# Turning all four groups of a unit's probabilities before the first values matmul, and alternating the values matmuls over four quadrants

## The chip, the cores and the metric

The kernel runs on one core of one Trainium2 chip. The metric is the device time in microseconds (us) of one execution. Engines are named as in the profile: PE is TensorE (its matmuls), PEld its weight loads, DVE is VectorE, ACT is ScalarE, POOL is GpSimd, SP is SyncE, which here only starts transfers.

## The reference

The input x has 4 sequences of 512 tokens with 128 features. Two layers follow each other, each of the form x = x + s(norm x) * silu(g(norm x)). In the first, s is a recurrence over the 512 tokens, state = tanh(p_t + state), and g is a small attention and eight experts. In the second, s is an attention in which each token's 16 heads attend to one another, and g is a feed-forward network that is chosen per sequence. The change lies in this attention alone:

```python
q, k, v = jnp.split(qkv, 3, axis=-1)          # 16 heads of 64 for each token
k = k + pos_enc[None, :, None, :]
attn = softmax(einsum('blhd,blgd->blhg', q, k) / scale)   # 16 x 16 for each token
out = einsum('blhg,blgd->blhd', attn, v)
return out.reshape(Bq, Lq, 16 * 64) @ w_out + b_out
```

## The kernel before

The second layer's attention is done in eight **units** of 256 tokens (0 to 7). A unit is two halves j of 128 tokens. Four tokens with their 16 heads are one block of 64 rows, so that a matmul of 64 x 64 does the scores or the values of four tokens at once; scores between different tokens are masked. A unit's blocks are dealt over j, over two rounds r and over `top`, the upper or lower 64 partitions. A pair (r, j) is a group, so each unit has four groups of 16 values matmuls.

PE's program is written out by hand, in order. For each unit u it has: the projections for unit u + 1 (`project_v`, L829; `project_heads` for q and k, L809), the turning of the probabilities (`turn_probs`, L870), the values (`values`, L889), the scores of unit u + 1 (`scores`, masks at L849 and products at L858), and the output projection of unit u (`attention_out`, L900). A matmul of float32 shows in the trace as two records, here called passes; a transpose or a matmul of bfloat16 shows as one. So the 64 values matmuls of a unit are 128 passes, in groups of 32, and its 16 transposes are 16.

What stands between them: POOL spreads a group's probabilities into `pex` (`spread_probs`, L575). PE turns a group with four transposes into a PSUM bank, `TR[j]`, which is bank 3 or 4. ACT copies that bank into `ptT[:, j]` (`turned_copy`, L1138) and raises `tcopy`. `values(u, r, j)` waits for it and writes columns j * 64 onwards of `O[r][top]`, that is banks 1 and 2 in round 0 and 5 and 6 in round 1. It raises `pvd`. When both j of a round are done, ACT copies the two banks out (`o_copy`, L1129). The scores of the next unit wait for the copies of round 0, since they write banks 1 and 2; `attention_out` waits for all four copies. Since there are only two banks TR and two buffers ptT, the turning of round 1 waits for the copies of round 0, and its copies wait for the values of round 0. Banks 5 and 6 are also two of the four in which q and k are projected (`RING`); `q_free` and `k_free` count the copies that empty them.

The steps of the recurrence (DVE add at L1742, ACT tanh at L1200) run through units 0 to 3: both engines' other work is put between the steps by a table of steps and a budget, so that `turned_copy` and `o_copy` of a unit come no earlier than at certain steps. In unit 3 the recurrence ends (its last step begins at 348.3 us), and units 4 to 7 have none. Unit 4 is followed by the feed-forward network.

SP stores and reloads v between units: `v_load(u + 1)` (L403) starts 8 transfers of 128 KB, some 11 us after the unit's `project_v`. PE's own instructions reach it over DMA queue q8.

## Time and profile before

| | |
|---|---|
| runs | 475.94, 470.70, 475.57 us; median 475.57 us |
| profiled execution | 476.2 us, of it a span of 474.4 us |
| mean granted clock of TensorE | 0.948 |
| PE busy | 399.2 us, 84% of the span, 5364 passes |
| DVE, ACT, POOL busy | 288.3, 224.3, 159.6 us |
| units 1, 2, 3 last (from one project_v to the next) | 26.1, 26.1, 26.4 us |

The 1.8 us between the span and the profiled execution's time lie outside the trace. Matmuls overlap, so a stretch of PE is read by its length from first start to the next stretch's start, not by busy time. "Issue" as the releaser of a wait means that the engine waited for nothing that the profile shows.

### The profile page before, as it was taken

To read this page: it belongs to the slowest core of one execution; us is meant where nothing else is said; L and a number is where in the kernel's file an instruction comes from. 1 tells how busy PE (TensorE), PEld (TensorE's weight loads), DVE (VectorE), ACT (ScalarE), POOL (GpSimd) and SP (SyncE) were. 2 spreads that over 40 slices of the span, in tenths; PEclk is the share of its full clock that TensorE was granted. 3 is DMA by queue.
4 is the path that set the end of the run, shared out by engine and by line. 5 is a ranking of instruction groups with operands and counts; after the bars stand their busy time and mean duration, and the time that the engine had idled before them with its cause. 6 is when DMAs were issued, how large, how long until landed. Compare 5 with 4: busy or idle time off the path is not lost.

```text
span 474.4 us, 13523 instructions
## 1 busy us (share of the span) xinstructions
PE 399.2 (84%) x5364; PEld 299.1 (63%) x5364; DVE 288.3 (61%) x1125; ACT 224.3 (47%) x908; POOL 159.6 (34%) x201
## 2 busy tenths in 40 slices
PE   3666299997896999999787799999899889969975
PEld 1225267664575676677656668687788756768865
DVE  2685758777546655568767777665757225717271
ACT  1333464547443655456447437474633532622512
POOL 4197713162401844034401404360324400320650
PEclk9956789999897999999899999999999999999989
DMA  7910000000000000000025537153443630371611
GB/s 207 396 49 1 2 0 0 2 1 1 0 3 0 0 2 2 0 1 1 3 46 134 140 47 164 15 128 55 102 82 91 96 86 0 93 113 39 139 41 35
DMA packets 44051, 27.46 MB, mean 58 GB/s; under 512 B 35411, under 2 KB 40532, under 8 KB 43476
## 3 DMA queue, kind: packets, MB, share of 16 engines
q1 hardware_dynamic: 43988, 26.60, 24.2%
q8 instruction: 42, 0.69, 0.6%
q14 instruction: 21, 0.17, 0.1%
HBM read 17.16 MB, written 9.44 MB: 56 GB/s over the span
## 4 chain that ended last, share of the span: by engine, by line
PE 45%; DVE 20%; issue 18%; ACT 9%; POOL 5%; DMA 2%; SPq 0%; DVEq 0%; ACTq 0%; POOLq 0%
PE bank L706 9%; PE bank L716 8%; PE bank L809 5%; DVE bank L1742 4%; PE bank L900 4%; PE bank L889 3%; ACT state L1200 3%; PE bank L829 3%; PE bank L644 2%; DVE x L1552 2%; POOL sums_words L575 2%; PE bank L650 2%; DVE x L1286 2%; PE bank L858 2%; PE bank L870 2%
## 5 line engine op out<-in xcount | busy, mean ns | idle before, releaser
L1200 ACT ACTIVATE state<-bank 128x4 f32<-128x4 f32 x512 | 91.2, 178 | 132.7 <-DVE bank L1742 128.3
L1742 DVE TENSOR_TENSOR bank<-bank,state 128x4 f32<-128x4 f32 x511 | 84.5, 165 | 83.0 <-ACT state L1200 79.3
L575 POOL TENSOR_TENSOR sums_words<-sums_words,own_token 128x512 f32<-128x512 f32 x32 | 32.4, 1044 | 152.6 <-DVE sums_words L1609 152.6
L706 PE MATMUL bank<-hnT,w 128*128 128x512 f32 x128 | 67.3, 640 | 7.4 <-ACT hg_words L1102 7.3
L716 PEld LDWEIGHTS bank<-w,hg_words 128*128 128x128 f32 x512 | 62.7, 193 | 15.5 <-issue 14.9
L809 PE MATMUL bank<-xn2T,w_qkv 128*64 128x128 f32 x1024 | 60.6, 278 | 7.5 <-ACT heads_words L1114 3.8
L809 PEld LDWEIGHTS bank<-xn2T,w_qkv 128*64 128x64 f32 x1024 | 57.0, 139 | 14.2 <-DVE xn_tok L1619 7.8
L716 PE MATMUL bank<-w,hg_words 128*128 128x128 f32 x512 | 63.0, 276 | 0.4 <-ACT hg_words L1102 0.4
L1102 ACT ACTIVATE hg_words<-bank 128x256 f32<-128x256 f32 x128 | 48.0, 382 | 22.7 <-PE bank L706 22.4
L1114 ACT ACTIVATE heads_words<-bank,bqk 128x128 f32<-128x128 f32 x128 | 40.1, 367 | 18.5 <-PE bank L809 18.5
L456 POOL TENSOR_TENSOR rstd<-var,exps 128x4 f32<-128x4 f32 x12 | 12.3, 1021 | 92.6 <-DVE var L1233 92.6
L706 PEld LDWEIGHTS bank<-hnT,w 128*128 128x128 f32 x128 | 22.9, 202 | 30.3 <-ACT hg_words L1102 18.1
L1552 DVE SCALAR_TENSOR_TENSOR x<-bank,gates,x 128x128 f32<-128x128 f32 x128 | 40.9, 343 | 0.4 <-PE bank L716 0.4
L889 PE MATMUL bank<-sums_words,w 64*64 64x64 f32 x1024 | 35.1, 225 | 6.9 <-ACT sums_words L1138 5.5
L889 PEld LDWEIGHTS bank<-sums_words,w 64*64 64x64 f32 x1024 | 31.6, 138 | 11.7 <-ACT sums_words L1138 8.7
L900 PE MATMUL bank<-w_out,z_tok 64*64 64x128 f32 x1024 | 33.1, 276 | 5.1 <-issue 3.9
L1588 DVE TENSOR_REDUCE sums_words<-bank 128x128 f32<-128x512 f32 x32 | 21.0, 684 | 22.6 <-PE bank L858 22.6
L900 PEld LDWEIGHTS bank<-w_out,z_tok 64*64 64x64 f32 x1024 | 30.3, 137 | 6.5 <-issue 5.1
L829 PE MATMUL bank<-w_qkv,xn2T 128*128 128x512 f32 x64 | 29.6, 605 | 0.8 <-DVE sums_words L1588 0.8
L1138 ACT COPY sums_words<-bank 128x512 f32<-128x512 f32 x32 | 18.4, 585 | 20.3 <-PE bank L870 20.3
L1572 DVE TENSOR_TENSOR heads_words<-bank,early_words 128x512 f32<-128x512 f32 x32 | 22.0, 688 | 9.1 <-PE bank L809 8.8
L507 POOL TENSOR_TENSOR ex<-base_e,ex 128x32 f32<-128x32 f32 x3 | 16.3, 5441 | 31.6 <-DVE ex L1412 31.6
(145 smaller groups left out, 566.0 us busy)
## 6 DMA issues: line engine op xcount, KB each, us to landing
v_by_token<-xn_tok SPq DMA_DIRECT2D x16, 512.0 KB, 4.9
w<-v_by_token SPq DMA_DIRECT2D x64, 128.0 KB, 3.8
w<-in_w SPq DMA_DIRECT2D x2, 1024.0 KB, 9.0
w_qkv<-in_w_qkv SPq DMA_DIRECT2D x1, 1536.0 KB
ew<-in_experts SPq DMA_DIRECT2D x4, 257.5 KB, 3.9
x_tok<-in_x SPq DMA_DIRECT2D x4, 256.0 KB, 3.1
w_out<-in_w_out SPq DMA_DIRECT2D x1, 1024.0 KB
out_x<-hnT SPq DMA_DIRECT2D x8, 128.0 KB, 2.7
```

Of the source, the lines that this page charges most:

```text
L575: nc.gpsimd.tensor_tensor(pex[:, j, r].rearrange("p n (a g t) -> p (n a g) t", a=2, t=TB), sc1[:, j, r].rearrange("p n g -> p (n g)").unsq ...
L706: pe.matmul(bank[1 + n % 2][:], w1[:, (e * F + f * P):(e * F + (f + 1) * P)], h2T[:, c].rearrange("p b t -> p (b t)"), start=True, stop=Tr ...
L716: mm = pe.matmul(bank[3 + i % 2][:, b * D:(b + 1) * D], hg[:, (FT * i + f) % 4, b * P:(b + 1) * P], w2[:, e, f, :], start=(f == 0 and b == ...
L809: mm = pe.matmul(RING[use % 4][j * HD1:(j + 1) * HD1, n * P:(n + 1) * P], w_qkv[:, part, h * HD1:(h + 1) * HD1], xc(u, j), start=(n == 0), ...
L829: pe.matmul(RING[n][:], xc(u, j), w_qkv[:, 2, half * 512:(half + 1) * 512], start=True, stop=True).then_inc(v_ready, 1)
L889: mm = pe.matmul(O[r][top][j * HD1:(j + 1) * HD1, (2 * n + c) * COLS:(2 * n + c + 1) * COLS], vb[u % 2][rows, i, :], ptT[rows, j, n, c * C ...
L900: mm = pe.matmul(PR[j][top * 64:(top + 1) * 64, 0:D], onT[rows, h, top * 64:(top + 1) * 64], w_out[rows, h, :], start=(h == 0), stop=(h == ...
L1102: o = nc.scalar.activation(hg[:, n % 4, cols], bank[1 + n % 2][:, cols], ACT.Gelu)
L1114: q = nc.scalar.activation(qT[:, :, h * TB:(h + 1) * TB], RING[2 * quad % 4][:, n * P:(n + 1) * P].rearrange("p (i t) -> p i t", t=TB), AC ...
L1200: nc.scalar.activation(state[:, t // P, :, t % P], PX[t // P % 2][:].rearrange("p (b t) -> p b t", b=B)[:, :, t % P], ACT.Tanh).then_inc(c ...
L1552: ins_ = nc.vector.scalar_tensor_tensor(out=x1[:, c, b, :], in0=bank[3 + i % 2][:, b * D:(b + 1) * D], scalar=gates[:, c * B + b, e:e + 1] ...
L1742: nc.vector.tensor_tensor(now, now, prev, ALU.add).then_inc(chain_sum, 1)
```

## The change

`TR` becomes `[[bank 3, bank 4], [bank 5, bank 6]]`, indexed by r and j, and `ptT` gets a second buffer per j for round 1, in `heads_words`. All four groups are turned first; then come `values(u, 0)` and `values(u, 1)`, each with the matmuls of both j. Within them the loop over j is now inside the one over the blocks, so that four matmuls in a row go to (j 0, top 0), (j 0, top 1), (j 1, top 0), (j 1, top 1): four different pairs of a row half (top) and a column half (j) of the array, where before only two alternated. The wait for `q_free` and `k_free` moves from the first values to the first transpose of round 1. `pvd` counts two per unit instead of four. The same instructions are issued otherwise, by the same engines.

```diff
-        TR = [bank[3], bank[4]]
+        TR = [[bank[3], bank[4]], [bank[5], bank[6]]]
...
             def turn_probs(u, r, j):
-                g = group_of(u, r, j)
-                pe.wait_ge(spread, g + 1)
-                if r:
-                    pe.wait_ge(tcopy, g - 1)
-                elif u:
+                pe.wait_ge(spread, group_of(u, r, j) + 1)
+                if r == 0 and u:
                     pe.wait_ge(sc_max, 4 * u + 2 + j + 1)
-                for n in range(4):
-                    mm = pe.transpose(TR[j][:, n * P:(n + 1) * P], pex[:, j, r, n, :], ident[:])
-                mm.then_inc(turned, 1)
-
-            def values(u, r, j):
-
-                g = group_of(u, r, j)
-                pe.wait_ge(tcopy, g + 1)
-                if r == 0 and j == 0:
-                    pe.wait_ge(v_in, 128 * u + 128)
+                if r == 1 and j == 0:
                     if u + 1 < UNITS:
                         pe.wait_ge(q_free, 4 * u + 8)
                         pe.wait_ge(k_free, 4 * u + 8)
                     else:
                         pe.wait_ge(s_free, 2 * u)
                 for n in range(4):
+                    mm = pe.transpose(TR[r][j][:, n * P:(n + 1) * P], pex[:, j, r, n, :], ident[:])
+                mm.then_inc(turned, 1)
+
+            def values(u, r):
+
+                pe.wait_ge(tcopy, 4 * u + 2 * r + 2)
+                if r == 0:
+                    pe.wait_ge(v_in, 128 * u + 128)
+                for n in range(4):
                     for c in range(2):
...
+                        for j in range(2):
+                            i = j * (UNIT // 16) + 8 * r + 2 * n + c
+                            for top in range(2):
...
                 mm.then_inc(pvd, 1)
...
             def turned_copy(u, r, j):
                 g = group_of(u, r, j)
                 act.wait_ge(turned, g + 1)
-                if g >= 2:
-                    act.wait_ge(pvd, g - 1)
-                nc.scalar.copy(ptT[:, j].rearrange("p n c -> p (n c)"), TR[j][:]).then_inc(tcopy, 1)
+                if u:
+                    act.wait_ge(pvd, 2 * u + r - 1)
+                nc.scalar.copy(ptT[r][:, j].rearrange("p n c -> p (n c)"), TR[r][j][:]).then_inc(tcopy, 1)
```

PE's order in unit 6, from the second group's transposes on, is this before; the other units have the same. L870 are the transposes, L889 the values; `q_copied`, `k_copied` are q_free and k_free, `turned_probs_copied` is tcopy, `v_by_block_loaded` is v_in:

```order
L870 MATMUL bank<-ident,sums_words 128x128 [waits block_scores_ready,probs_spread]
L870 MATMUL bank<-ident,sums_words 128x128 x3
L889 MATMUL bank<-sums_words,w 64x64 [waits q_copied,k_copied,v_by_block_loaded,turned_probs_copied]
L889 MATMUL bank<-sums_words,w 64x64 x15
L870 MATMUL bank<-ident,sums_words 128x128 [waits turned_probs_copied,probs_spread]
L870 MATMUL bank<-ident,sums_words 128x128 x3
L889 MATMUL bank<-sums_words,w 64x64 [waits turned_probs_copied]
L889 MATMUL bank<-sums_words,w 64x64 x15
L870 MATMUL bank<-ident,sums_words 128x128 [waits turned_probs_copied,probs_spread]
```

And this is the changed kernel at the same place (L873 are the transposes, L887 the values):

```order
L873 MATMUL bank<-ident,sums_words 128x128 [waits block_scores_ready,probs_spread]
L873 MATMUL bank<-ident,sums_words 128x128 x3
L873 MATMUL bank<-ident,sums_words 128x128 [waits k_copied,q_copied,probs_spread]
L873 MATMUL bank<-ident,sums_words 128x128 x3
L873 MATMUL bank<-ident,sums_words 128x128 [waits probs_spread]
L873 MATMUL bank<-ident,sums_words 128x128 x3
L887 MATMUL bank<-sums_words,w 64x64 [waits v_by_block_loaded,turned_probs_copied]
L887 MATMUL bank<-sums_words,w 64x64 x31
L887 MATMUL bank<-heads_words,w 64x64 [waits turned_probs_copied]
L887 MATMUL bank<-heads_words,w 64x64 x31
```

The groups of 16 values matmuls between transposes have become two of 32 behind all the transposes; the waits of transposes for ACT's copies are gone, and the wait for the copies of q and k stands at the third group's transposes.

ACT in unit 6 before, with the banks' numbers: its four copies of turned probabilities (L1138) and four of values (L1129).

```order
L1138 COPY sums_words<-bank3 128x512
L1138 COPY sums_words<-bank4 128x512
L1138 COPY sums_words<-bank3 128x512
L1138 COPY sums_words<-bank4 128x512
L1129 COPY z_tok<-bank1 128x16x32
```

ACT in the changed kernel at the same place:

```order
L1133 COPY sums_words<-bank3 128x512
L1133 COPY sums_words<-bank4 128x512
L1133 COPY heads_words<-bank5 128x512
L1133 COPY heads_words<-bank6 128x512
L1124 COPY z_tok<-bank1 128x16x32
```

ACT's copies keep their order; only the source banks and destinations of round 1 differ. The orders of DVE, POOL and SP are as before.

## Rows read from the trace of the kernel before

**Rows 1.** Page, DMA queues: packets, MB, share of 16 engines.

```profile
q8 instruction: 42, 0.69, 0.6%
```

**Rows 2.** Stretch of units 1 and 2: us, busy of each engine, clock, DMA.

```profile
290.00:320.00 30.00, 27.17 (x603) 22.73 (x603) 20.28 (x84) 17.58 (x78) 13.25 (x12) 1.00 0.43 86
```

**Rows 3.** Waits of PE: us in total, times, longest us.

```profile
PE bank L858 <- issue: 5.9, 4, 4.0
...
PE bank L900 <- issue: 3.9, 5, 1.5
```

**Rows 4.** PE in unit 5: start us, us, line, what, records [idle before <-releaser].

```profile
413.18 1.09 PE L870 MATMUL bank<-ident,sums_words 128*128 128x128 f32 x8
...
417.84 1.91 PE L889 MATMUL bank<-sums_words,w 64*64 64x64 f32 x64
...
419.87 1.13 PE L858 MATMUL bank<-heads_words 64*64 64x64 f32 x64
...
421.01 0.66 PE L858 MATMUL bank<-heads_words 64*64 64x64 f32 x32
425.65 1.12 PE L858 MATMUL bank<-heads_words 64*64 64x64 f32 x30 [3.97 <-issue]
...
426.56 4.62 PE L900 MATMUL bank<-w_out,z_tok 64*64 64x128 f32 x127
```

**Rows 5.** SP in unit 5: the eight loads of v.

```profile
414.38 5.26 SPq L403 DMA_DIRECT2D w<-v_by_token  x8
```

**Rows 6.** DMA queues from 422.8 to 423.0 us.

```profile
q8 instruction: 1, 0.02, 44.0%
```

**Rows 7.** PE in unit 4, last values, and between two pauses.

```profile
373.83 1.91 PE L889 MATMUL bank<-sums_words,w 64*64 64x64 f32 x64
...
378.30 0.98 PE L858 MATMUL bank<-heads_words 64*64 64x64 f32 x51 [0.58 <-issue]
379.07 0.27 PE L900 MATMUL bank<-w_out,z_tok 64*64 64x128 f32 x1
379.11 0.23 PE L858 MATMUL bank<-heads_words 64*64 64x64 f32 x3
379.17 2.25 PE L900 MATMUL bank<-w_out,z_tok 64*64 64x128 f32 x73
382.31 1.75 PE L900 MATMUL bank<-w_out,z_tok 64*64 64x128 f32 x54 [0.89 <-issue]
```

**Rows 8.** PE in unit 2.

```profile
318.02 1.15 PE L889 MATMUL bank<-sums_words,w 64*64 64x64 f32 x32 [0.92 <-ACT sums_words L1138]
...
323.71 0.41 PE L849 MATMUL bank<-masks 64*64 64x512 bf16 x4 [0.45 <-ACT z_tok L1129]
...
327.67 2.84 PE L900 MATMUL bank<-w_out,z_tok 64*64 64x128 f32 x92 [0.39 <-issue]
```

**Rows 9.** ACT in unit 2: copies of turned probabilities and of values.

```profile
318.35 0.58 ACT L1138 COPY sums_words<-bank 128x512 f32<-128x512 f32 x1
...
319.79 0.58 ACT L1138 COPY sums_words<-bank 128x512 f32<-128x512 f32 x1 [0.78 <-PE bank L870]
...
321.45 0.58 ACT L1138 COPY sums_words<-bank 128x512 f32<-128x512 f32 x1 [0.59 <-PE bank L870]
...
322.43 0.58 ACT L1129 COPY z_tok<-bank 128x512 f32<-128x512 f32 x1
```

**Rows 10.** PE in unit 0: the last values.

```profile
268.31 1.15 PE L889 MATMUL bank<-sums_words,w 64*64 64x64 f32 x32 [1.81 <-ACT sums_words L1138]
```

**Rows 11.** POOL in unit 7: the spreading.

```profile
456.39 4.17 POOL L575 TENSOR_TENSOR sums_words<-sums_words,own_token 128x512 f32<-128x512 f32 x4 [9.34 <-DVE sums_words L1609]
```

**Rows 12.** PE in unit 7.

```profile
459.12 1.90 PE L889 MATMUL bank<-sums_words,w 64*64 64x64 f32 x32
...
463.94 1.91 PE L889 MATMUL bank<-sums_words,w 64*64 64x64 f32 x64
```

**Rows 13.** The low clock in unit 7.

```profile
459.30:462.60 3.30, 3.30 (x48) 2.85 (x48) 1.42 (x2) 1.01 (x2) 3.05 (x6) 0.50 0.02 5
```

More of the change, by code:

```diff
@@ L296, in build @@
         pex = over(sums_words, (2, 2, 4, 2 * COLS))
-        ptT = over(sums_words, (2, 4, 2 * COLS), 2048)
+        ptT = [over(sums_words, (2, 4, 2 * COLS), 2048), over(heads_words, (2, 4, 2 * COLS), 10240)]
         sc1 = over(sums_words, (2, 2, 8, H1), 3072)
@@ L399, in v_load @@
                 if u >= 2:
-                    sp.wait_ge(pvd, 4 * (u - 1))
+                    sp.wait_ge(pvd, 2 * (u - 1))
                 for top in range(2):
@@ L974, in _ @@
                     policy_hidden()
-                turn_probs(u, 0, 0)
-                turn_probs(u, 0, 1)
-                values(u, 0, 0)
-                turn_probs(u, 1, 0)
-                values(u, 0, 1)
-                turn_probs(u, 1, 1)
-                values(u, 1, 0)
-                values(u, 1, 1)
+                for r in range(2):
+                    for j in range(2):
+                        turn_probs(u, r, j)
+                values(u, 0)
+                values(u, 1)
                 if u == STATE_UNIT[1]:
@@ L1122, in o_copy @@
             def o_copy(u, r):
-                act.wait_ge(pvd, 4 * u + 2 * r + 2)
+                act.wait_ge(pvd, 2 * u + r + 1)
                 if r == 0 and u:
```

10 lines of the change are left out of this document (4 added, 6 removed).

## The prediction

> **What bounds the kernel now.** I first looked at busy time by stretch. Up to 260 us the eight units have not begun their values, and nothing that the change touches runs there. From 260 us on PE is the engine that is nearly always busy: 27.17 of 30 us in a stretch of units 1 and 2 [rows 2]; DVE, the next, has 20.28. So I read PE's timeline there, unit by unit, for every place where it pauses, and then ACT's, to see who makes it pause. The recurrence shares ACT and DVE with units 0 to 3, so I asked whether it sets the pace there. Its steps are drawn out where a copy among them waits for PE: in unit 2 the copies of turned probabilities wait 0.78 and 0.59 us for PE's transposes [rows 9]. The recurrence runs behind PE, not ahead of it.
>
> PE's pauses are of two kinds. Some wait for ACT's copies: 0.92 us before the first values and 0.45 us before the next scores in unit 2 [rows 8]. The others are put down to "issue" and lie all in the dense stretch of scores and output projection: 5.9 us in 4 waits and 3.9 us in 5 [rows 3], the longest 3.97 us in unit 5 [rows 4]. They are **instruction fetches**. Queue q8 moved 42 packets of 16 KB [rows 1], and PE ran 5364 passes, that is 128 passes to a packet. Between two such pauses lie exactly 51 + 1 + 3 + 73 = 128 passes [rows 7], and all others lie at multiples of 128 from there, within what the extra waits shift. In unit 5 the packet of q8 starts near 422.9 us [rows 6] and PE goes on at 425.65, some 2.8 us later. The request seems to go out when PE crosses the boundary before: 128 passes earlier. That gives a turn (crossing to going on) of 4.0 us behind unit 4 (378.30 to 382.31), of 3.2 us in unit 2 (the crossing is 40 passes into the first round of scores, about 324.5, and PE goes on at 327.67 [rows 8]), and of 6.8 us in unit 5. There the crossing is 24 passes before the end of the values, about 418.9, and the eight loads of v that SP issues until 419.64 [rows 5] are in flight. Whoever runs 128 passes in less than such a turn, waits.
>
> The Trainium skill (Runtime: NRT & Kernel Launch, section Instruction fetch mechanics) says that instructions are refilled in 16 KiB blocks, the next one while the current one runs, and that crossing a boundary is "mostly hidden". This trace agrees with the block and not with the hiding, by the 9.8 us above; if it were hidden the sum below would have no term for it and come to some 463.7 us.
>
> **The change part by part.**
>
> *Rate of the values.* In groups that alternate over two quadrants, 32 passes take 1.15 us [rows 8] with a last one of 0.22, so one starts every 30 ns. The scores have the same shape, 64 x 64 x 64 float32, and alternate over four: 64 passes take 1.13 us, one every 14.5 ns [rows 4]. The values' new order names rows and columns in the same sequence as the scores and also gives each row half its own bank. So I take 14.5 ns; a round (64 passes) takes 0.95 us from first start to the next start, where it took 1.9.
>
> *Turning ahead.* 16 transposes take 2.1 us in one go (8 in 1.09 [rows 4]). ACT copies four banks in 4 x 0.54 = 2.2 us behind them. No transpose waits for a copy any more.
>
> *Units 5 and 6* (no recurrence). In unit 5: transposes from 413.18 to 415.3; POOL has done its fourth spread before the last group's transposes need it. Values of round 0 from 415.3 to 416.3, round 1 from 416.3 (the fourth copy ends at 416.1) to 417.3. ACT copies round 0's values from 416.4 to 417.6, and the scores start at 417.7 instead of 419.65. That is 2.0 us, and so in unit 6. *Unit 4* starts its values later, since ACT loads a table first, and ends them 2.3 us earlier.
>
> *Units 1 to 3.* Here ACT's copies are held to steps. In unit 2 the second copy still starts at 318.35; the third starts at 318.9 instead of 319.79 and the fourth at 319.9 instead of 321.45, at their steps. The first copy of values comes at its step, at 320.85 instead of 322.43 [rows 9]. The scores follow it: 1.5 us earlier. That is less than the 2 us of work removed; what is late next is the steps' own pace. *Unit 0*: the fourth copy is held by the recurrence's step on DVE and not by PE, and PE waits 1.81 us for it [rows 10]. The last values start where they did: 0.
>
> *The moved wait* for the copies of q and k stands before the third group's transposes, and the rest of the unit is queued behind it. In unit 2 the last q copy ends where the first of the four copies starts, at 317.3, so both groups are turned by 318.5, before the second copy, at 318.93, lets the values start. It costs nothing; without that cover at most the 1.1 us of two groups. Buffers, `pvd` on ACT and on SP: those waits are for work of a unit ago, nothing.
>
> *Fetches.* The boundaries stay where they are in the program, within 7 passes. Units 1 to 3: the chain of turns allows 1.4, 1.5, 1.4. Unit 4: crossings 1.9 us earlier, turns as before: 1.9 instead of 2.3. Unit 5: the request now goes out at 416.9, two microseconds deeper into the loads' start rather than at their end. In unit 4 a request that met the same loads went out 18 passes into the last values, at 374.4, and PE went on at 378.30 [rows 7], a turn of 3.9; nothing in units 1 to 3 or 6 was longer at that place. So PE goes on at about 420.5 to 420.8 instead of 425.65. The next turn then meets the loads' tail and the stores: I allow it 6 us, which costs 2 us at the next boundary, where there is none now. Nor does the output projection run at the low clock, which made it last 4.62 us [rows 4] where it otherwise takes 3.7. Together I take 4.0 us for unit 5, between 1.5 (the pause remains) and 5.5 (it vanishes). Unit 6: its boundary at the second round of scores is bound by a fetch already; I take 1.0, between 0 and 2.
>
> *Unit 7*, the tail. POOL spreads a group every 1.04 us from 456.39 to 460.56 [rows 11], so the fourth group's transposes end at 461.3 to 461.7. Before, the values ended at 465.85 [rows 12]. The clock is at 1.2 GHz here (0.50 [rows 13]), and 32 passes took 1.90 us [rows 12]. With four quadrants, cold until 462.7 and warm then, the values end at 464.3, and ACT's four copies of them at 465.6 instead of 466.97: 1.4. All warm it would be 2.4. I take 1.7.
>
> The sum: 0 + 1.4 + 1.5 + 1.4 + 1.9 + 4.0 + 1.0 + 1.7 = 12.9 us. The profiled execution took 476.2, 0.6 above the median of 475.57, so it becomes **463.3 us**, 2.6% under the median. The runs before spread over 5.2 us, as much as the pause of unit 5 with its low clock, so a median may lie some us off for that reason alone.
>
> **The rivals.** *Fetches take it back* (15%): where they meet the loads of v, in units 4 to 6, PE goes on when the traffic lets it and not earlier. For it speaks the turn of 6.8 us; against it that it was asked for at the loads' end. Then units 1 to 3 and 7 are left: 4.3 + 1.7 = 6.0, 470.2 us. *The pause goes wholly and the clock stays up* (15%): 4.5 + 2.3 + 5.5 + 1.5 + 2.4 = 16.2, 460.0 us. *The quadrants don't overlap* (10%), that is the change doesn't do what it says and a pass stays at 30 ns: only the waits go, 0.9 us in each of units 1 to 3, 0.6 in 4 to 6, 0.7 in 7: 5.2, 471.0 us. The scores' rate speaks against it. *Slower* (3%): requests now fall into the loads of v in every unit, and each of the two turns behind the values, in units 1 to 6, costs unit 5's 6.8 us instead of the usual 3.4 to 4. That is 12 x 3 = 36 less the slack of some 1 us each and the 12.9 won: near 487 us. It decides from a mean turn of some 5 us on. Against it: of the turns within loads only one was over 4.6.
>
> **How the numbers follow.** My forecast has 57%, its own range 459.5 to 467. The range reaches on to the other cases: 458.5 to 469.5 leaves out half of the two cases near 470 and 471, the slower one and a little of the best, under 2 in 10. A change of 2%, 9.5 us, is about what a measurement of this kernel can tell from none: 466.1 and below. That holds nine tenths of the forecast's case and the case of 460, 66%; slower by 2% is the one case of 3%; 31% are left for within.
>
> **What would show it.** Values of a round in one stretch of 64 passes of 1.15 us; if 1.9 or more, the quadrants failed. In unit 2, the first copy of values 1.6 us after the fourth copy of turned probabilities is due by its step, and scores 1.5 us earlier in the unit. Pauses put down to issue still 128 passes apart; unit 5's under 2 us, and perhaps a new one in the output projection. In the tail, under 1 us between the end of round 0's and the start of round 1's values. What would make me wrong is a turn of a fetch that depends on the load traffic otherwise than these few rows show.

## The result and the profile after

The changed kernel takes **471.70 us** (median of 20 runs, 466.31 to 476.28), the kernel before beside it 475.43 (20 runs). The ratio is 0.9922, 95% interval 0.9894 to 0.9950: 3.7 us won, where 12.9 were forecast. The time is above the range that was forecast (459.5 to 467). The profiled execution took 472.1 us, its span is 470.3.

First the page: PE runs the same 5364 passes from the same 42 packets of instructions as before [rows 1], and is busy for 385.4 us. The work and the code are the same. PE is busy for 13.8 us less (399.2 before), since the passes of the values overlap more, but the span is only 4.1 us shorter (474.4 before). The rest became idle time of PE.

```profile
PE 385.4 (82%) x5364; PEld 286.6 (61%) x5364; DVE 288.7 (61%) x1125; ACT 223.3 (47%) x908; POOL 159.6 (34%) x201
...
q8 instruction: 42, 0.69, 0.7%
```

The waits of PE tell which gaps. The columns are those of [rows 3]: us in total, times, the longest.

```profile
PE bank L858 <- issue: 8.6, 7, 2.2
...
PE bank L898 <- issue: 4.8, 6, 1.7
...
PE bank L887 <- issue: 2.1, 1, 2.1
```

L858 is the scores, L898 the output projection (L900 before), L887 the values (L889 before). The pauses for instructions grew from 9.8 us to 15.5 in these three, from 9 of them to 14. The longest shrank from 4.0 us to 2.2. Not every new gap is of this kind: PE also waits for ACT, as in unit 0 below.

Where the units gained and lost follows from the start of each unit's v projection (L829, before unit u's turning) in the two traces. A unit here runs from one such start to the next; unit 6 ends with the first transposes of unit 7, and the last row is the tail.

| stretch | before, us | after, us | won | forecast |
|---|---|---|---|---|
| unit 0 | 31.8 | 34.1 | -2.3 | 0 |
| unit 1 | 26.2 | 26.9 | -0.7 | 1.4 |
| unit 2 | 26.1 | 25.4 | +0.7 | 1.5 |
| unit 3 | 26.4 | 27.1 | -0.8 | 1.4 |
| unit 4 | 45.3 | 43.1 | +2.2 | 1.9 |
| unit 5 | 29.0 | 26.4 | +2.6 | 4.0 |
| unit 6 | 26.4 | 26.1 | +0.3 | 1.0 |
| unit 7: first transposes to its output projection | 9.5 | 7.1 | +2.5 | 1.7 |

The rows add up to 4.5 us, by one trace of each kernel; the spans of the two traces differ by 4.1, the medians by 3.7. Since the runs of one kernel spread over 10 us, a single row is worth less than it looks, unless other traces repeat it.

Inside a unit the table falls apart into two parts. From the first transpose of the probabilities to the masks that open the next scores, unit 1 took 7.65 us and takes 6.07, unit 2 7.64 and 6.07, unit 3 8.20 and 6.63: 1.6 us earlier each, forecast 1.5. In units 1 and 2 this stretch is the same within 0.02 us in the trace of every kernel with the change, and in that of every kernel without it. Units 4 and 6 are 2.5 and 2.0 earlier. From there to the output projection unit 1 took 2.45 us and takes 4.74, unit 2 2.29 and 3.05, unit 3 3.13 and 5.53, unit 6 2.33 and 4.11. What the values won, the scores lost.

PE's timeline of unit 1 shows the loss. Columns as in [rows 4].

```profile
295.44 1.16 PE L887 MATMUL bank<-sums_words,w 64*64 64x64 f32 x64 [0.49 <-ACT sums_words L1133]
296.96 1.16 PE L887 MATMUL bank<-heads_words,w 64*64 64x64 f32 x64 [0.36 <-ACT heads_words L1133]
...
298.79 1.12 PE L858 MATMUL bank<-heads_words 64*64 64x64 f32 x64
...
299.94 0.42 PE L858 MATMUL bank<-heads_words 64*64 64x64 f32 x14
302.56 0.97 PE L858 MATMUL bank<-heads_words 64*64 64x64 f32 x50 [2.20 <-issue]
303.31 2.36 PE L898 MATMUL bank<-w_out,z_tok 64*64 64x128 f32 x78
306.01 1.69 PE L898 MATMUL bank<-w_out,z_tok 64*64 64x128 f32 x50 [0.34 <-issue]
```

A round of values is one stretch of 64 passes in 1.16 us, as forecast. The two pauses still have 50 + 78 = 128 passes between them. Counting 128 back from the first one (64 + 14 scores, 8 of the masks, then 42 of the values) puts the crossing 22 passes into the second round of values, at 297.3. Waits among the instructions can shift such a count by a few passes. PE goes on at 302.56: a turn of 5.2 us. The next turn, 302.56 to 306.01, takes 3.45. In unit 2 the turn behind the values is 4.0 us (323.03 to 327.02), in unit 3 4.5 (347.96 to 352.47), in unit 6 4.5 (443.73 to 448.25). The forecast counted on 3.2 to 3.9 for these.

What is in flight there is the loads of v. SP's timeline has them from 292.57 on (the row's columns are start, us, engine, line), across that crossing:

```profile
292.57 5.28 SPq L403 DMA_DIRECT2D w<-v_by_token  x8
```

and the view of the DMA queues from 299.2 to 299.5 us has the packet of instructions among 147 others (packets, MB, share of the 16 engines):

```profile
q1 hardware_dynamic: 147, 0.04, 139.6%
q8 instruction: 1, 0.02, 34.3%
```

Within that view the packet starts at 299.49. So it started some 2.2 us after the crossing, and PE went on 3.1 us after that.

Unit 5, where 4.0 us were expected, against [rows 4]:

```profile
414.42 2.10 PE L873 MATMUL bank<-ident,sums_words 128*128 128x128 f32 x16
416.45 1.16 PE L887 MATMUL bank<-sums_words,w 64*64 64x64 f32 x64
417.43 0.87 PE L887 MATMUL bank<-heads_words,w 64*64 64x64 f32 x47
420.44 0.50 PE L887 MATMUL bank<-heads_words,w 64*64 64x64 f32 x17 [2.13 <-issue]
...
420.94 1.85 PE L858 MATMUL bank<-heads_words 64*64 64x64 f32 x64
...
425.08 0.62 PE L858 MATMUL bank<-heads_words 64*64 64x64 f32 x26 [0.87 <-issue]
```

The boundary at which PE stood for 3.97 us is the one in the second round of scores; it goes on there at 425.08 now, after 0.87. But the boundary before it, in the values, where PE passed without a pause before, costs 2.13 us now, and the one behind it, in the projection, 0.31. Unit 5 starts 1.2 us later in this trace (first transpose at 414.42, not 413.18). Counted from there, the boundary in the scores is passed after 10.7 us, where it was 12.5. The scores between the first two pauses run at 1.85 us for 64 passes instead of 1.13, and the granted clock is the low one (0.50, 1.2 GHz) from 421.1 to 424.5; before, it was low in the output projection instead. The table of windows (columns as in [rows 13]):

```profile
270.90:274.30 3.40, 3.21 (x105) 2.79 (x100) 0.51 (x3) 2.07 (x8) 0.00 (x0) 0.50 1.31 155
421.10:424.50 3.40, 3.11 (x109) 2.82 (x100) 1.29 (x2) 0.95 (x2) 0.00 (x0) 0.50 1.05 178
```

In unit 7 the transposes follow POOL's spreading at its pace of 1.04 us, and the values come after them in one go and at the high clock; compare [rows 12], 1.90 us for 32 passes.

```profile
458.99 0.66 PE L873 MATMUL bank<-ident,sums_words 128*128 128x128 f32 x4 [0.39 <-POOL sums_words L575]
459.58 1.16 PE L887 MATMUL bank<-sums_words,w 64*64 64x64 f32 x64
460.56 1.11 PE L887 MATMUL bank<-heads_words,w 64*64 64x64 f32 x64
462.91 3.72 PE L898 MATMUL bank<-w_out,z_tok 64*64 64x128 f32 x128 [1.24 <-ACT z_tok L1124]
```

### The profile page after: what moved, and what is told of

Its sections match the earlier page's. It is cut to its first block, busy times and chain, and to the rows that moved or that the text cites. A ratio compares the mean times of both kernels' runs of the same rounds, so it can differ in the third digit from the quotient of the medians.

```text
span 470.3 us, 13506 instructions
## 1 busy us (share of the span) xinstructions
PE 385.4 (82%) x5364; PEld 286.6 (61%) x5364; DVE 288.7 (61%) x1125; ACT 223.3 (47%) x908; POOL 159.6 (34%) x201
## 3 DMA queue, kind: packets, MB, share of 16 engines
q1 hardware_dynamic: 43988, 26.60, 24.9%
## 4 chain that ended last, share of the span: by engine, by line
PE 44%; DVE 20%; issue 18%; ACT 9%; POOL 7%; DMA 1%; DVEq 0%; ACTq 0%; POOLq 0%
PE bank L706 9%; PE bank L716 8%; PE bank L809 6%; DVE bank L1737 4%; PE bank L898 4%; POOL sums_words L575 3%; PE bank L829 3%; ACT state L1195 3%; PE bank L644 2%; DVE x L1547 2%; PE bank L650 2%; PE bank L858 2%; DVE x L1281 2%; PE bank L622 2%; PE bank L660 2%
## 5 line engine op out<-in xcount | busy, mean ns | idle before, releaser
L706 PE MATMUL bank<-hnT,w 128*128 128x512 f32 x128 | 68.3, 650 | 5.6 <-ACT hg_words L1097 5.4
L809 PE MATMUL bank<-xn2T,w_qkv 128*64 128x128 f32 x1024 | 62.0, 282 | 7.2 <-ACT heads_words L1109 3.8
L809 PEld LDWEIGHTS bank<-xn2T,w_qkv 128*64 128x64 f32 x1024 | 58.6, 142 | 13.7 <-DVE xn_tok L1614 7.8
L898 PE MATMUL bank<-w_out,z_tok 64*64 64x128 f32 x1024 | 31.7, 271 | 6.0 <-issue 4.8
L898 PEld LDWEIGHTS bank<-w_out,z_tok 64*64 64x64 f32 x1024 | 28.8, 133 | 7.6 <-issue 6.1
L829 PE MATMUL bank<-w_qkv,xn2T 128*128 128x512 f32 x64 | 29.6, 605 | 0.8 <-DVE sums_words L1583 0.8
L858 PE MATMUL bank<-heads_words 64*64 64x64 f32 x1024 | 22.2, 233 | 8.6 <-issue 8.6
L858 PEld LDWEIGHTS bank<-heads_words 64*64 64x64 f32 x1024 | 21.3, 148 | 10.6 <-issue 10.0
L1614 DVE TENSOR_TENSOR xn_tok<-bank,bv_row 128x512 f32<-128x512 f32 x32 | 21.6, 685 | 3.1 <-PE bank L829 2.1
```

The source lines that it names most:

```text
L706: pe.matmul(bank[1 + n % 2][:], w1[:, (e * F + f * P):(e * F + (f + 1) * P)], h2T[:, c].rearrange("p b t -> p (b t)"), start=True, stop=Tr ...
L809: mm = pe.matmul(RING[use % 4][j * HD1:(j + 1) * HD1, n * P:(n + 1) * P], w_qkv[:, part, h * HD1:(h + 1) * HD1], xc(u, j), start=(n == 0), ...
L829: pe.matmul(RING[n][:], xc(u, j), w_qkv[:, 2, half * 512:(half + 1) * 512], start=True, stop=True).then_inc(v_ready, 1)
L858: mm = pe.matmul(S[r][j][c * COLS:(c + 1) * COLS, cols], qT[rows, i, :], kT[rows, i, :], start=False, stop=(n == 3 and top == 1), skip_gro ...
L898: mm = pe.matmul(PR[j][top * 64:(top + 1) * 64, 0:D], onT[rows, h, top * 64:(top + 1) * 64], w_out[rows, h, :], start=(h == 0), stop=(h == ...
```

## The experiments

The theory held from here on (F in the expectations) was that the gain is there and the turns of the instruction fetches take it back, above all where they meet the loads of v. Its rivals say that it never arrives, or goes elsewhere. But for the first two, kernels carry "after" or "before" in their name: they stand on the changed kernel or on the one before. Each ratio is against the kernel before, run beside it on the same chip. A line number in a row is that of the experiment's own kernel.

### Each half of the change alone

**Turning first, without alternating.** All four groups are turned ahead into four banks and four buffers, but the values run one j after the other, over two quadrants.

```diff
-                for n in range(4):
-                    for c in range(2):
-                        for j in range(2):
+                for j in range(2):
+                    for n in range(4):
+                        for c in range(2):
```

> Turned first with four banks and buffers as in the change, but the values of a round go j by j, so over two quadrants at 30 ns a pass (3.8 us of values a unit instead of 2.0). Theory F (the fetch of instructions, 128 passes per turn of 3.4 to 5.4 us, took the gain back): pauses put down to issue fall from the changed kernel's 15.6 us to about 10, as in the kernel before, so the slower values cost less than 8 x 1.8 = 14 us; I expect 472 to 475 us, between the two kernels. Rival R (ACT's copies at their steps hold units 0 to 3): units 1 to 3 are as long as in the changed kernel (26.9, 25.4, 27.1 us) with the pauses for ACT gone, units 4 to 6 are longer by 1.8 us each: 477.

Measured: 474.78 us, ratio 1.0008 (0.9970 to 1.0046). Nothing is won. F's time (472 to 475) holds, but not its pauses: about 10 us were expected and 13.7 came. Yet unit 1 goes from its first transpose to its scores in 6.17 us, where the whole change has 6.07 and the kernel before 7.65. So in units 1 and 2 turning ahead brings 1.5 of the 1.6 us and the four quadrants 0.1. In unit 3 the stretch is 7.37 us, against 6.63 with the whole change and 8.20 before: half and half. The quadrants earn their part also in units 4 and 6 (1.2 and 0.7 us of this stretch) and in unit 7, where this kernel takes 9.4 us, nearly as before. Its pauses, to which 0.9 us in the values come:

```profile
PE bank L858 <- issue: 7.4, 6, 2.3
PE bank L898 <- issue: 5.4, 6, 1.7
```

**Alternating, without turning first.** Both j of a round are turned, then their values alternate over four quadrants, with two banks and two buffers; the second round's transposes wait for the first round's copies.

```diff
-        ptT = [over(sums_words, (2, 4, 2 * COLS), 2048), over(heads_words, (2, 4, 2 * COLS), 10240)]
+        ptT = [over(sums_words, (2, 4, 2 * COLS), 2048)] * 2
-        TR = [[bank[3], bank[4]], [bank[5], bank[6]]]
+        TR = [[bank[3], bank[4]]] * 2
...
                 for r in range(2):
                     for j in range(2):
                         turn_probs(u, r, j)
-                values(u, 0)
-                values(u, 1)
+                    values(u, r)
...
```

> Values of both j together over four quadrants, but with the two banks and two buffers of the kernel before: turn, turn, values of round 0, turn, turn, values of round 1. PE now waits for ACT's copies in front of both rounds (0.5 to 1.2 us each) and values take 2.0 us a unit. Theory F: the pauses by issue lie between those of the two kernels, since the waits for copies give the fetch time: about 12 us, and the time 472 to 475. Rival R: the waits for the copies add to the changed kernel's time in each unit, 0.6 us or more: 477 or more.

Measured: 477.62 us, ratio 1.0071 (1.0030 to 1.0112), slower by 3.4 us. That is the rival's number and not F's, though F's pauses (about 12 us expected) came at 11.1. PE's timeline of unit 1 has the reason: with nothing else to issue it waits for ACT 1.90 us before the first round's values and 1.21 before the second's, and the masks ahead of the scores start at 300.04, 7.9 us after the first transpose, where it was 7.65 before. The trace is of the longest of this kernel's ten runs (481.02 us), so only its order and these waits are used.

```profile
295.04 1.16 PE L888 MATMUL bank<-sums_words,w 64*64 64x64 f32 x64 [1.90 <-ACT sums_words L1133]
296.13 1.09 PE L869 MATMUL bank<-ident,sums_words 128*128 128x128 f32 x8
298.43 1.16 PE L888 MATMUL bank<-sums_words,w 64*64 64x64 f32 x64 [1.21 <-ACT sums_words L1133]
```

So here the gain never arrives, because of waits for copies; the pauses for instructions are 1.3 us above those of the kernel before. The two halves need each other: 1.0008 and 1.0071 apart, 0.9922 together.

### Fewer passes at a dense place

**A wide output projection**, on top of the change and without it: 64 passes with a 128-wide stationary operand in place of 128 with 64-wide ones. The result is the same sum.

```diff
-                        for top in range(2):
-                            rows = slice(j * HD1, (j + 1) * HD1)
-                            mm = pe.matmul(PR[j][top * 64:(top + 1) * 64, 0:D], onT[rows, h, top * 64:(top + 1) * 64],
-                                           w_out[rows, h, :], start=(h == 0), stop=(h == H1 - 1), skip_group_check=True)
+                        rows = slice(j * HD1, (j + 1) * HD1)
+                        mm = pe.matmul(PR[j][:, 0:D], onT[rows, h, :],
+                                       w_out[rows, h, :], start=(h == 0), stop=(h == H1 - 1), skip_group_check=True)
```

> The changed kernel with the output projection in half as many matmuls, each with a stationary operand 128 wide instead of 64 (64 passes of 64 x 128 x 128 instead of 128 of 64 x 64 x 128), the same arithmetic. Theory F: if PE's time in it stays 3.7 us, a unit has 480 passes instead of 544, and the stretch of values, scores and projection 328 instead of 392, so about half a turn less a unit: pauses fall from 15.6 us to 6 or less, the time to 461 to 464 us. Rival R and the clock as cause: no pause depends on the number of instructions, 471 to 472 us.

> The kernel before with the same wide output projection. Theory F: its pauses by issue (9.8 us) all but go, since most lie in or just ahead of the projection: 466 to 468 us, and the change made on top of it is worth more than on the kernel before (5 us or more instead of 3.7). Rival R: 475, and the change is worth the same 3.7 us.

Measured: 470.27 us (0.9891, 0.9834 to 0.9948) with the change and 470.02 (0.9892, 0.9844 to 0.9940) without. The first misses its expectation by 6 us and more, the second by 2. And on top of the wide projection the change is worth nothing (470.02 and 470.27), where F expected 5 us or more. With the change, the pauses in the projection fell, but those in the scores stayed:

```profile
PE bank L858 <- issue: 7.8, 7, 2.1
PE bank L897 <- issue: 2.1, 2, 1.2
```

The stretch of transposes, values, masks and scores, 280 passes, is as dense as before, and the slack behind it comes too late for it. Without the change the same edit left 3.0 us of pauses of the 9.8. So what counts seems to be the density around the crossing, and not the number of passes in the unit; no run shows it more directly than this.

**Scores with one pass.** The copies of q and k are written in bfloat16, so a score is one pass instead of two. This lowers the precision of the scores.

```diff
-        qT = over(heads_words, (BLOCKS, COLS), 6144)
-        kT = over(heads_words, (BLOCKS, COLS), 8192)
+        qT = heads_words[:, 6144:7168].bitcast(BF16).rearrange("p (b c) -> p b c", b=BLOCKS)
+        kT = heads_words[:, 8192:9216].bitcast(BF16).rearrange("p (b c) -> p b c", b=BLOCKS)
```

> The changed kernel with q and k written as bfloat16 (the rounding of q and k is the only difference in what is computed), so that each scores matmul is one pass instead of two: 64 instead of 128 a unit, right in the dense stretch behind the values. Theory F (128 passes per turn): the stretch from the first transpose to the last score falls from 280 to 216 passes, half a turn, about 2 us, less a unit for units 0 to 6: 457 to 462 us. The work of PE itself that is saved is at most 0.95 us a round or 1.9 a unit, and it lay under the turns. Rival C (what was lost is the low clock, not the fetch): the stretch shortens by PE's own work alone where it is warm, and the low stretches stay: 460 to 465, with the pauses as long as before.

> The kernel before with q and k as bfloat16. Theory F: values at 30 ns a pass already give the fetch 3.8 us for 128, so with one-pass scores the pauses all but vanish and the time is 463 to 466; the change on top is then worth 3 to 6 us, of the 12 its work alone would save. Rival R: less than 1 us between the two.

Measured: 459.75 us (0.9632, 0.9549 to 0.9716) and 464.21 (0.9767, 0.9709 to 0.9826), both as F expected. Saving 64 of the passes in the dense stretch of each unit brings 11 us to the kernel before and more to the changed one (0.9632 against 0.9922); on top of it the change is worth 4.5 us by the two medians, 6.4 by the two ratios. Only a part of this is pauses. Where nothing pauses, scores with their masks take 1.43 us a unit instead of 2.29, which is 6 us in seven units, and the pauses fell from 9.8 to 4.9 us without the change and from 15.5 to 11.8 with it. So most of what the one-pass scores bring is PE's own work, and this pair doesn't tell F from a theory in which work alone counts.

### The loads out of the way

**No loads of v from unit 2 on.** v is stored and loaded for units 0 and 1 alone, and units 2 to 7 use those values: their v is left out, and so the result is another.

```diff
-                v_store(u)
-                v_load(u)
+                if u < 2:
+                    v_store(u)
+                    v_load(u)
```

> The changed kernel without the storing and loading of v from unit 2 on: units 2 to 7 use the v that units 0 and 1 left, so the values of these units are those of other tokens; all engines' instructions but SP's are the same. Theory F in its first form (the turns are long because the loads of v are in flight): turns of a fetch fall from 3.5 to 6.0 us to about 3.4 in every unit from 1 on, the pauses by some 6 us, and the time to 464 to 467. Rival T (the turn has a floor of 3.4 to 4 us whatever the traffic, and the loads only add to it now and then): 469 to 471. Rival R (ACT's steps): no change at all, 471.7.

> The kernel before without the same stores and loads of v. Theory F: the pause of unit 5 (4 us, with the low clock after it) goes, the others shrink by 0.5 us each: 467 to 470, and the change on top of it is worth about 4 us, as with the loads. Rival T: only the pause of unit 5 goes, 470 to 472.

Measured: 462.77 us (0.9764, 0.9698 to 0.9830) with the change, 470.99 (0.9940, 0.9900 to 0.9979) without it. Without the traffic the change is worth **8.2 us** by the two medians (8.4 by the ratios), where it was 3.7. F in its first form expected 464 to 467, 467 to 470 and a worth of about 4 us: the direction is right, the first two miss by 1 us each, and the worth is twice what it said. The pauses of PE fell too, from 15.5 us to 6.3 with the change (9.8 to 2.8 without):

```profile
PE bank L899 <- issue: 3.2, 6, 1.4
PE bank L859 <- issue: 2.1, 4, 1.1
PE bank L888 <- issue: 1.0, 1, 1.0
```

and in unit 1 PE goes on at 299.94 and at 303.39: a turn of 3.45 us with hardly a DMA in flight. The other turns from unit 1 on took 3.06 to 3.73, with one exception, below.

```profile
299.94 0.97 PE L859 MATMUL bank<-heads_words 64*64 64x64 f32 x50 [0.19 <-issue]
...
303.39 1.69 PE L899 MATMUL bank<-w_out,z_tok 64*64 64x128 f32 x50 [0.34 <-issue]
```

The exception is unit 5. Its boundary in the values still costs a pause, and the turn that ends there, counted from the first of the transposes, takes 4.9 us (6.0 in the changed kernel):

```profile
407.85 2.10 PE L874 MATMUL bank<-ident,sums_words 128*128 128x128 f32 x16
...
412.77 0.50 PE L888 MATMUL bank<-heads_words,w 64*64 64x64 f32 x17 [1.04 <-issue]
```

The packet starts at 410.42, although from 407.6 to 410.4 no DMA packet at all is on its way. So the loads don't explain all of this turn, nor does its place in the program: with the loads later (next section) the packet started 2.6 us behind the first transpose in one trace, with the same pause of 1.04 us, and 0.8 us behind it in the other, with no pause there. What delays it is open.

**The loads later.** Nothing is left out here. Each unit's v goes through one of two areas in DRAM, and SP issues its load only when the output projection of the unit before is done (`s_ready`), so that it runs beside the projections of v, q and k, whose passes are long. One unit's load (u = FFN_UNIT + 1) is moved behind the loads of the experts' weights on SP, which must not wait for it.

```diff
+                v_dram = v_drams[u % 2]
...
+                if u:
+                    sp.wait_ge(s_ready, u)
...
-                v_load(u)
+                if u != FFN_UNIT + 1:
+                    v_load(u)
```

> The changed kernel with nothing left out, but each unit's loads of v start when the output projection before them is done, so they run beside the sparse projections (8 passes in 3.7 us, 128 in 7.2 us) instead of beside values and scores; v goes through two buffers in DRAM instead of one. Theory F+T (a turn has a floor of 3.45 us and the loads of v add to it): most turns in the dense stretch come down to 3.45 to 4.0, the pauses from 21.6 to about 13 us, and the time to 464 to 467, near the 462.8 of the kernel without the loads; what is short of it is the store of v, which now meets the values. Rival S (what the kernel without the loads won came from something else that the loads disturb, not from when they run): 471.

> The kernel before with the same later loads of v. F+T: 470 to 472, since values at 30 ns a pass hide most turns already; the change on top of it is worth 5 to 8 us instead of 3.7. Rival S: 474, and the change is worth 3.7 on top.

Measured: 466.30 us (0.9828, 0.9748 to 0.9908) with the change, 477.15 (1.0036, 0.9997 to 1.0075) without, the latter a miss by 5 us. The last unit has no projections behind which its load could hide. It lands late, and PE stood before that unit's first values for 6 us; the tail took 16.1 us instead of 9.5, and 11.5 instead of 7.1 with the change. The row is of the kernel without the change.

```profile
458.36 1.97 PE L895 MATMUL bank<-sums_words,w 64*64 64x64 f32 x32 [6.00 <-issue]
```

The profile calls this one "issue" as well, though a load is what is missing.

**The loads later, except the last unit's.** The same, with one condition changed.

```diff
-                if u:
+                if 0 < u < UNITS - 1:
                     sp.wait_ge(s_ready, u)
```

> The changed kernel with the later loads of v for units 1 to 6 only; the last unit's go out when they did, since in the kernel with all loads later the last values waited for them (11.5 us from the last unit's first transpose to its projection instead of 7.1). F+T: the tail falls back to 7.1 us, unit 6's fetches meet the loads again for 1 to 2 us: 462 to 465 us. If the loads' time of flight were not the cause of the long turns, only the tail's 4.4 us would separate it from the changed kernel's opposite sign: 471.

> The kernel before with the same: its tail falls from 16.1 to 9.5 us, and the time from 477 to 470 to 472. The change on top is worth 7 to 8 us, as it was without the loads (8.2), against 3.7 with the loads where they were.

Measured: **462.32 us** (0.9787, 0.9727 to 0.9847) with the change, 470.16 (0.9920, 0.9882 to 0.9959) without it. The change is worth 7.8 us by the medians here, 6.3 by the ratios, with nothing left out. (Of the 8.7 us between the two traces 2.3 lie ahead of unit 0, where the change touches nothing, which speaks for the lower number.) The ranges of the two, 460.69 to 462.60 and 468.51 to 471.47, lie 5.9 us apart. In the five dense stretches the share of the DMA engines' time goes from 0.55 to 0.77 down to 0.02 to 0.09 in four of them (the last has the load that was left where it was). One row of each kernel, for unit 1, first of the changed kernel, then of this one; the DMA share is the second number from the end:

```profile
292.50:303.00 10.50, 6.65 (x261) 5.73 (x263) 6.56 (x33) 6.62 (x27) 6.29 (x7) 1.00 0.77 101
```

```profile
290.80:302.80 12.00, 9.38 (x364) 8.21 (x366) 8.69 (x40) 7.32 (x31) 6.28 (x7) 1.00 0.04 11
```

PE's timeline of unit 1 with the loads later: the values are as they were in the changed kernel, the 2.20 us before the scores' last 50 passes are gone, and of the scores only 0.35 us are still lost (64 passes in 1.48 instead of 1.13).

```profile
295.23 1.16 PE L893 MATMUL bank<-heads_words,w 64*64 64x64 f32 x64 [0.36 <-ACT heads_words L1139]
...
298.20 1.48 PE L864 MATMUL bank<-heads_words 64*64 64x64 f32 x64
299.47 2.36 PE L904 MATMUL bank<-w_out,z_tok 64*64 64x128 f32 x78
302.72 1.69 PE L904 MATMUL bank<-w_out,z_tok 64*64 64x128 f32 x50 [0.89 <-issue]
```

The crossing is now at 295.6 or so, again 22 passes into the second round. The packet's view, from 296.2 to 296.5 us, has nothing else in it:

```profile
q8 instruction: 1, 0.02, 23.8%
```

It starts at 296.27, some 0.7 us after the crossing instead of 2.2. The second part is shorter too: the pass at the boundary runs 3.1 us after the crossing, 2.5 after the packet's start. In the changed kernel PE went on 2.9 to 3.1 us after the packet's start at the boundary behind the values of units 1, 2, 3 and 6; in the kernel without loads it was 2.3 to 2.7.

Unit by unit, this pair tells where the change's worth lies once the loads are away, by the same points as the first table:

| stretch | without | with | won | forecast |
|---|---|---|---|---|
| unit 0 | 30.6 | 33.5 | -2.9 | 0 |
| units 1, 2, 3 | 26.1, 26.3, 26.9 | 25.3, 24.4, 25.1 | +4.5 | 4.3 |
| unit 4 | 43.8 | 43.3 | +0.4 | 1.9 |
| unit 5 | 24.8 | 24.2 | +0.5 | 4.0 |
| unit 6 | 26.3 | 24.9 | +1.4 | 1.0 |
| unit 7 | 9.5 | 7.1 | +2.5 | 1.7 |

### Put together

The loads later (all of them) with the one-pass scores, and with both that and the wide projection; then the last with the last unit's load where it was. Their edits are those shown.

> The changed kernel with the later loads and with q and k as bfloat16, so one pass a scores matmul. F+T: both remedies act on the same pauses, so less than their sum (5 + 12): 450 to 456 us. Rival S: 459 to 460, as with bfloat16 alone.

> The same with the wide output projection as well (64 passes instead of 128). F+T: the projection at 29 ns a pass hides a turn by itself, so halving its passes takes only what pauses are left in it: 448 to 454 us, at most 3 us better than without. If halving passes were worth its count alone it would be 8 units x half a turn, 14 us better.

> The changed kernel with later loads for units 1 to 6, q and k as bfloat16 and the wide output projection: the tail of 11.2 us falls to 7.5: 450 to 453 us.

Measured: 457.57 us (0.9610, 0.9552 to 0.9667), a miss by 1.6; 455.47 (0.9560, 0.9503 to 0.9617), a miss by 1.5; and **450.28** (0.9538, 0.9477 to 0.9600; 449.02 to 451.59), as expected. The two misses are the late load of the last unit: their tails take 9.3 and 11.2 us. The last of the three is the fastest version of all, 4.6% under the kernel before. Who wants the scores in float32 has 462.32 from moving the loads. Its pauses for instructions are down to these:

```profile
PE bank L864 <- issue: 2.3, 3, 0.9
...
PE bank L903 <- issue: 0.7, 1, 0.7
```

## Why the prediction was wrong

**The part on the values held.** A round takes one stretch of 1.16 us (forecast 1.15). Units 1 to 3 reach their scores 1.6 us earlier (1.5). The wait that was moved ahead of the third group's transposes costs nothing: in unit 3 it lasts 0.77 us, but the values behind it wait another 0.49 us for ACT's copy all the same. Unit 0 reaches its scores after 9.24 us in both kernels, as forecast: nothing won there. The quadrants overlap, so the rival in which they don't is out: 64 passes in 1.16 us is one every 15 ns, the scores' rate. The Trainium skill says the same (TensorEngine Tiling (Array Packing), section Key Properties): tiles work independently of each other, in loading weights and in multiplying; this trace agrees, with 64 passes in 1.16 us over four tiles where two took 1.91.

**The tail** brought 2.5 us instead of 1.7. It is the case "all warm" with 2.4: the clock stayed at 2.4 GHz through the values.

**The step that failed is the one on fetches, "Units 1 to 3: the chain of turns allows 1.4, 1.5, 1.4".** It measured -0.7, +0.7 and -0.8 us: 5.1 us of the 9.2 that are missing; unit 0 has 2.3, unit 5 1.4 and unit 6 0.7 of the rest, the tail gave 0.8 back and unit 4 0.3, and the last 0.8 is the difference between the table's sum and that of the medians. Its structure was right: pauses still 128 passes apart, and whoever runs 128 passes in less than a turn waits. What was mis-sized is the first turn behind the values, taken as the 3.2 us of unit 2 and its like; it took 5.2, 4.0 and 4.5. I had read the turn from places where the crossing lay behind the last of SP's issues of loads (unit 1: 299.2, the issues until 295.2). The change makes the unit reach the crossing earlier, while the loads of v are still issued, and the packet then comes later: 2.2 us after the crossing in unit 1 against 0.7 with the loads away. In the rivals' list I had written that of the turns within loads only one was over 4.6; that was a statement on a trace in which such turns were few. One of those few was also misread: in unit 4 eight passes of L912 stand between the values and the scores, so the request went out 26 passes into the last values, at 374.6, and the turn was 3.7 us, not 3.9.

That it is the loads for units 1 to 3, and not the change's own structure, the pairs show: with the loads removed or moved the same three units win 4.2 and 4.5 us, against 4.3 forecast, and the whole change by the medians 8.2 and 7.8 (by the ratios 8.4 and 6.3) instead of 3.7. The Trainium skill (DMA: Bandwidth & Descriptors, section Issuing engines are not separate DMA queues) says that transfers started by different engines run on the same 16 DMA engines and interleave. Here the instruction packets behave so too, by the start of the packet 2.2 us after the crossing among the loads and 0.7 us without them.

**Unit 5** was to bring 4.0 and brought 2.6. The term is inside its bounds of 1.5 to 5.5, but not by its own mechanism. It let PE pass the boundary in the values at 416.9 and go on at the one in the scores at 420.5 to 420.8, some 5 us earlier than before. In the trace PE stood at the first of the two until 420.44, the end of a turn of 6.0 us that the term didn't have, and at the second it went on at 425.08; counted from the unit's first transpose that is 1.8 us earlier. That 420.44 lies near the forecast's 420.5 is chance: it is another boundary. Nor had the term a price for the low clock in the scores between them. What was saved besides: the next turn took 3.7 us, not the 6 that were allowed, and the projection ran at the high clock. **Unit 6** brought 0.3 instead of 1.0, within its bounds of 0 to 2, by a turn of 4.5 us.

**Unit 0** was put at nothing and lost 2.3 us. The trace has two stretches of low clock there, where the one before has none. It is low from 253.9 to 257.3, ahead of the first transpose, where the change touches nothing: the projections' 112 passes take 8.24 us there. It is low again from 270.9 to 274.3, behind PE's wait of 3.46 us for ACT:

```profile
270.21 1.43 PE L887 MATMUL bank<-heads_words,w 64*64 64x64 f32 x64 [3.46 <-ACT heads_words L1133]
...
272.23 1.95 PE L858 MATMUL bank<-heads_words 64*64 64x64 f32 x64
```

The second one stands in every trace of these kernels, with the change and without it, but one (269.2 and 270.4 us in two of those without): the one without it is the trace of before that the forecast rests on. The first stands in five of the traces, one of them without the change; four of the five are of the changed kernel or stand on it, and these have 33.0 to 34.1 us in unit 0. In two pairs in which neither kernel has it the change loses only 0.3 us (with one-pass scores, 29.3 to 29.6) and 0.9 (loads later, 30.6 to 31.5). So most of the 2.3 us goes with a low clock ahead of anything that the change touches. Three more traces have a low stretch at some 248 us, and they too are of kernels with the change, so seven of the nine with the whole change have one ahead of the first transpose, and one of the six without it. Whether the change makes that stretch likelier by some way stays open; no run tells that apart.

**Of the rivals**, the one on the quadrants (471.0 us) came nearest to 471.70 in size, by chance, since the quadrants do overlap. "Fetches take it back" (470.2 us) has the mechanism that is at work. But it put the loss into units 4 to 6 and let units 1 to 3 keep their 4.3. It fell the other way round: unit 4 won 2.2 and unit 5 2.6. The slower rival had the right mechanism for units 1 to 3 and a price (6.8 us a turn) from the worst case; the turns that it needed, 5 us and more on the mean, came in units 0, 1 and 5 alone (5.4, 5.2 and 6.0).

**What remains** of the missing 9.2 us with the loads away: 12.9 forecast, 7.8 measured by the medians and 6.3 by the ratios. In that pair the pauses are 9.3 us with the change and 3.6 without it, because no turn at which PE waited was under some 3 us and PE, being faster, waits at more of them. 2.2 us of it are the pauses in unit 5's values and scores, of which the first isn't explained. Unit 5's pause of 3.97 us, the largest term of the sum, is gone from the kernel without the change as well (unit 5 falls from 29.0 to 24.8), so that gain no longer counts for the change.

The rule of the Trainium skill that stands in the prediction (Runtime: NRT & Kernel Launch, section Instruction fetch mechanics), a crossing "mostly hidden", would have given 463.7 us. The runs disagree by 15.5 us of pauses in the changed kernel. What that section says besides, that the next page is fetched while the current one runs and strictly in sequence, agrees with pauses 128 passes apart and with packets that, in the dense stretches, start only after the crossing before: of what lies ahead, it seems, no more than one packet is on its way.

## What to carry to other kernels

Where an engine issues long rows of tiny instructions, count them per packet of code: here the 128 passes from one boundary to the next took PE some 3 to 3.5 us at the least wherever it waited, so work saved in a stretch that is already this dense comes back as pauses in part. Passes saved there lower both: the one-pass scores brought 11 us and more, of which some 6 are their own work. Keep transfers of many small packets away from such a stretch: issuing the same loads a few microseconds later, beside work of few long instructions, took some 4 us off the unchanged kernel (0.9920) and 6 or more off the changed one (0.9922 to 0.9787). And read the price of a fetch, a wait or a transfer at the time at which it will happen after the change, with the traffic of that time, not at the time at which it happens now.

## What the runs showed of the hardware

- With hardly any DMA traffic, 128 passes of PE's program took at least 2.9 us from one boundary at which PE waited to the next (unit 3 of the kernel before with the loads later, 348.43 to 351.30), and 3.45 us again and again. Counted from elsewhere than from boundary to boundary, 128 passes can be faster: 2.0 us from 243.36 on in the kernel before. Among the loads of v it was 3.9 to 6.0 us in the changed kernel, and 6.8 once in the kernel before.
- The packet of instructions showed no precedence over data. In unit 1 it started 0.7 us after the crossing when the DMA engines were idle and 2.2 us after it among the loads. In unit 5 of the kernel without the loads it came 2.6 us after the first transpose, near which the crossing lies, with idle DMA engines too; that is open.
- Over four quadrants 64 passes run at 15 ns each, but 3.45 us / 128 = 27 ns a pass is what the fetches let through for longer. Two quadrants, at 30 ns, are nearly there already.
- After pauses of 2 us and more PE's granted clock was at the low level for 3.4 us in units 0 and 5 (0.50, 1.2 GHz), and the scores behind took some 0.7 to 0.8 us more (64 passes in 1.85 to 1.95 us instead of 1.13). In unit 1 a pause of 2.20 us had no such stretch behind it.
- A wait that the profile calls "issue" was a fetch in most cases and a late load in one (6.00 us). The number of passes since the last such wait tells them apart: 75 there, where fetches lie 128 or a multiple of it apart, less a few passes for waits.
